# Two graph-attention layers: the order of work in the last rounds of pairs

## What was changed

SyncE issues the six loads of the put-off inputs at the start of the slot of pair 118, no longer at its end. GpSimd adds their bias behind the normalising and the value bias of its slots, three in the slot of pair 118 before `finish`, three in that of pair 120. TensorE computes the scores of pairs 124/125 and 126/127 one slot earlier, between the two V tiles. The residuals and outputs of pairs 120 to 123 move from the slot of pair 124 to the slots that follow those pairs by one. In the last slot one of the two earlier projections moves behind the value mix, and ScalarE and VectorE take the last two pairs' y one by one, with a residual between them.

```diff
--- before.py
+++ after.py
@@ -418,6 +418,8 @@
                 if switch(s, LOOPS, GROUP + 2):
                     sp.wait_ge(wv_low, 2 * s.layer + 3)
                     load_w(s.layer + 1, P1)
+                if s.at(0) == OWN - 2 * BOTH:
+                    end_res()
                 if s.has(LOAD):
                     for plus in range(LOAD, LOAD + BOTH):
                         next_x(s, plus)
@@ -435,13 +437,8 @@
                     for plus in range(BOTH):
                         output(s, plus)
                         next_res(s, plus + BOTH)
-                if s.at(0) == OWN - 2 * BOTH:
-                    end_res()
-                if s.at(0) == SLOTS - 2 * BOTH:
-                    for plus in range(-2 * BOTH, BOTH):
-                        output(s, plus)
-                if s.at(0) == SLOTS - BOTH:
-                    for plus in range(BOTH):
+                if s.at(0) >= OWN:
+                    for plus in range(-BOTH, BOTH if s.at(0) == SLOTS - BOTH else 0):
                         output(s, plus)
 
             run_slots(sp, slots, peel=1)
@@ -535,25 +532,23 @@
                 par = 1 - (s.k // GROUP) % 2
                 tiles = NEXT_TILES[s.p // BOTH]
                 more = s.has(s.tile_pair(tiles[0]))
-                def earlier_projections():
-                    if s.has(-BOTH):
-                        if s.fixed and s.j == 0 and s.k == BOTH:
-                            pe.wait_ge(wp_low, 2 * s.layer + 2)
-                        for plus in range(-BOTH, 0):
-                            pe.wait_ge(yl_kept, s.count(plus + 1) + YL_CREDIT)
-                            pe.wait_ge(v_copied, s.count(plus + BOTH + 1))
-                            project(s, plus)
-
-                if more:
-                    earlier_projections()
-                if s.has(BOTH):
+                def earlier_projection(plus):
+                    pe.wait_ge(yl_kept, s.count(plus + 1) + YL_CREDIT)
+                    pe.wait_ge(v_copied, s.count(plus + BOTH + 1))
+                    project(s, plus)
+
+                if s.has(-BOTH):
+                    if s.fixed and s.j == 0 and s.k == BOTH:
+                        pe.wait_ge(wp_low, 2 * s.layer + 2)
+                    earlier_projection(-2)
+                    if s.at(0) < SLOTS - BOTH:
+                        earlier_projection(-1)
+                if s.at(0) < OWN:
                     if s.p == GROUP - BOTH:
                         pe.wait_ge(qk_kept, s.tiles(TILES - 1))
                     pe.wait_ge(masked, s.count(BOTH))
                     pe.sem_inc(passed, 1)
                     scores(s, BOTH)
-                if not more:
-                    earlier_projections()
 
                 if more:
                     if tiles[0] == TILES:
@@ -575,6 +570,8 @@
                 mix(0)
                 mix(1).then_inc(pv_done, 1)
 
+                if s.at(0) == SLOTS - BOTH:
+                    earlier_projection(-1)
                 if s.has(BOTH):
                     if switch(s, LOOPS, GROUP + 2):
                         pe.wait_ge(wv_low, 2 * s.layer + 4)
@@ -584,6 +581,12 @@
                         else:
                             pe.wait_ge(z_copied, s.count(plus - BOTH + 1) + ZS_CREDIT)
                         values(s, plus + BOTH)
+                        if plus == 0 and OWN - BOTH <= s.at(0) < SLOTS - 2 * BOTH:
+                            if s.at(0) == OWN - BOTH:
+                                pe.wait_ge(qk_kept, s.tiles(TILES - 1))
+                            pe.wait_ge(masked, s.count(2 * BOTH))
+                            pe.sem_inc(passed, 1)
+                            scores(s, 2 * BOTH)
 
             run_slots(pe, slots, peel=1)
             last = Slot(LAYERS - 1, LOOPS, UNROLL - BOTH)
@@ -673,14 +676,14 @@
                 for i, t in enumerate(tiles):
                     if more:
                         keep_qk(t, par, s.pair(s.tile_pair(t))[0], s.tiles(t))
-                    if i < BOTH and not more:
+                    if i < BOTH and s.has(BOTH):
+                        exp(s, BOTH + i)
+                    if i < BOTH and OWN <= s.at(0) < SLOTS - BOTH:
                         if s.at(i - BOTH) == OWN:
                             act.wait_ge(xt_kept, SLOTS)
                             for b in range(2):
                                 act.wait_ge(t_stored[b], LOADED * (PAIRS // 2 + 1))
                         copy_z(s, i - BOTH)
-                    if i < BOTH and s.has(BOTH):
-                        exp(s, BOTH + i)
                     if switch(s, LOOPS, 0) and i == 1:
                         act.wait_ge(qk_done, TILES * (PAIRS // GROUP * (s.layer + 1) - 1) + KT)
                         split_w(s.layer + 1, K0)
@@ -689,8 +692,13 @@
                         act.wait_ge(qk_done, TILES * PAIRS // GROUP * (s.layer + 1))
                         split_w(s.layer + 1, Q0)
                         split_w(s.layer + 1, Q1)
+                if s.at(0) == SLOTS - BOTH:
+                    copy_z(s, -2)
                 act.wait_ge(pv_done, s.both(1))
                 for i in range(BOTH):
+                    if s.at(i) == SLOTS - 1:
+                        copy_z(s, -1)
+                        act.wait_ge(yl_kept, s.count(i) + YL_CREDIT)
                     nc.scalar.copy(by_graph(y_h[i]), ps_y[:, :, i, :, :]).then_inc(yh_kept, 1)
                 for plus in range(BOTH, 2 * BOTH):
                     if s.has(plus):
@@ -824,10 +832,12 @@
                 nc.vector.bn_aggr(mean_var[b][:], stats[:]).then_inc(var_ready, 1)
 
             def keep_yl(s):
-                dve.wait_ge(yh_kept, s.count(BOTH))
                 for i in range(BOTH):
+                    dve.wait_ge(yh_kept, s.count(i + 1 if s.at(0) == SLOTS - BOTH else BOTH))
                     nc.vector.tensor_tensor(by_graph(y_l[i]), ps_y[:, :, i, :, :], by_graph(y_h[i]).bitcast(FP32),
                                             ALU.subtract).then_inc(yl_kept, 1)
+                    if s.at(i) == SLOTS - BOTH:
+                        residual(s, -BOTH)
 
             def residual(s, plus):
                 add_residual(s, plus)
@@ -839,11 +849,11 @@
                     dve.wait_ge(s_done, s.both(2))
                     shift_both(s, BOTH)
                     sum_both(s, BOTH)
-                    if s.at(0) >= OWN:
+                    if s.at(0) == SLOTS - 2 * BOTH:
                         keep_yl(s)
                     dve.wait_ge(shuffled, s.both(1, MOVES))
                     transpose_both(s, BOTH)
-                if s.at(0) < OWN:
+                if s.at(0) != SLOTS - 2 * BOTH:
                     keep_yl(s)
                 if s.has(XA):
                     for plus in range(XA, XA + BOTH):
@@ -856,12 +866,10 @@
                 if s.at(0) < OWN - BOTH:
                     for plus in range(BOTH):
                         residual(s, plus)
-                if s.at(0) == SLOTS - 2 * BOTH:
-                    for plus in range(-2 * BOTH, 0):
+                if OWN <= s.at(0) < SLOTS - BOTH:
+                    for plus in range(-BOTH, 0):
                         residual(s, plus)
                 if s.at(0) == SLOTS - BOTH:
-                    residual(s, -2)
-                    keep_yl(s)
                     for plus in range(-1, BOTH):
                         residual(s, plus)
 
@@ -925,8 +933,6 @@
                         pool.wait_ge(res_loaded[plus], s.ring(plus, 2))
                         nc.gpsimd.tensor_tensor(x_res[plus][:], x_res[plus][:], b_p[:, s.layer, :],
                                                 ALU.add).then_inc(xb_ready, 1)
-                if s.at(0) == OWN - BOTH:
-                    end_bias(range(ENDING // 2, ENDING))
                 if s.has(BOTH):
                     for plus in range(BOTH, 2 * BOTH):
                         normalise(s, plus)
@@ -938,19 +944,18 @@
                         split_low(s.layer + 1, Q1, wq_low)
                     for plus in range(BOTH, 2 * BOTH):
                         add_v_bias(s, plus)
+                if s.at(0) == OWN - 2 * BOTH:
+                    pool.wait_ge(end_loaded, ENDING * LOADED)
+                    end_bias(range(ENDING // 2))
+                if s.at(0) == OWN - BOTH:
+                    end_bias(range(ENDING // 2, ENDING))
                 if switch(s, LOOPS, GROUP):
                     split_low(s.layer + 1, V0, wv_low)
                 if s.at(0) < OWN - BOTH:
                     for plus in range(BOTH):
                         finish(s, plus)
-                if s.at(0) == OWN - 2 * BOTH:
-                    pool.wait_ge(end_loaded, ENDING * LOADED)
-                    end_bias(range(ENDING // 2))
-                if s.at(0) == SLOTS - 2 * BOTH:
-                    for plus in range(-2 * BOTH, 0):
-                        finish(s, plus)
-                if s.at(0) == SLOTS - BOTH:
-                    for plus in range(-BOTH, BOTH):
+                if s.at(0) >= OWN:
```

(1 more changed line is left out.)

## What the kernel has to compute

```python
def layer(x, Wqkv, bqkv, Wproj, bproj, adj):      # b=128, n=64, e=512, h=16, dh=32
    qkv = (x @ Wqkv + bqkv).reshape(b, n, 3, h, dh)
    q, k, v = jnp.transpose(qkv, (2, 0, 3, 1, 4))
    mask = adj + jnp.eye(n, dtype=adj.dtype) > 0
    scores = jnp.einsum('bhnd,bhmd->bhnm', q, k) * scale
    scores = jnp.where(mask[None, None], scores, jnp.finfo(scores.dtype).min)
    attn = jax.nn.softmax(scores, axis=-1)
    y = jnp.einsum('bhnm,bhmd->bhnd', attn, v)
    y = jnp.transpose(y, (0, 2, 1, 3)).reshape(b, n, e)
    return y @ Wproj + bproj
x = _layernorm(x + layer(x, ...layer 0..., adj), axis=-1)
x = _layernorm(x + layer(x, ...layer 1..., adj), axis=-1)
```

## Where the time went without the edit

| | before |
|---|---|
| time, median of 3 | 1693.09 us |
| time of the profiled execution | 1692.4 us |
| span in the profile | 1690.5 us |
| TensorE busy | 1658.2 us (98%) |
| VectorE busy | 1320.7 us (78%) |
| GpSimd busy | 882.3 us (52%) |
| ScalarE busy | 606.3 us (36%) |
| share of TensorE in the chain that ended last | 97% |

### Profiler output for the unedited kernel

How to read it: one execution, slowest core, us unless ns; L and a number is a source line. 1 busy time by engine, 2 the same in 40 slices (tenths; PEclk the granted TensorE clock), 3 DMA queues, 4 the chain that set the end, 5 groups by cost and what they waited for, 6 DMA issues and landing times.

```text
span 1690.5 us, 54220 instructions
## 1 busy us (share of the span) xinstructions
PE 1658.2 (98%) x22528; PEld 1327.5 (79%) x22528; DVE 1320.7 (78%) x1608; ACT 606.3 (36%) x913; POOL 882.3 (52%) x912
## 2 busy tenths in 40 slices
PE   7999999999999999999999999999999999999986
PEld 6888887778888788888787888788778878888865
DVE  3888788788787787887888777777777778788666
ACT  4343333333333333334443333333333333333322
POOL 2455555554554554556666545445445455554455
PEclk9999999999999999999999999999999999999998
DMA  6344445434444444464654334334433443343333
GB/s 213 74 126 129 114 117 147 114 114 134 118 126 124 124 130 114 124 175 116 163 148 117 102 97 112 108 89 107 114 95 102 112 104 101 101 107 96 79 92 95
DMA packets 126572, 197.52 MB, mean 117 GB/s; under 512 B 19344, under 2 KB 60304, under 8 KB 126352
## 3 DMA queue, kind: packets, MB, share of 16 engines
q1 hardware_dynamic: 126352, 194.14, 42.0%
HBM read 76.62 MB, written 50.33 MB: 75 GB/s over the span
## 4 chain that ended last, share of the span: by engine, by line
PE 97%; POOL 1%; DMA 1%; DVE 1%; issue 0%; ACT 0%; SPq 0%; POOLq 0%; DVEq 0%
PE ps_d L456 30%; PE ps_d L458 28%; PE ps_d L457 28%; PE ps_s L477 6%; PE ps_y L495 5%; POOL w_stage L920 0%; DMA w_stage<-hidden 0%; POOL e_s L876 0%; DMA w_stage<-wqkv 0%; POOL x_res L926 0%; DVE xt_l L765 0%; SPq L392 0%; DVE stats L820 0%; DVE y_l L829 0%; DVE wqk_l L776 0%
## 5 line engine op out<-in xcount | busy, mean ns | idle before, releaser
L456 PE MATMUL ps_d<-xt_h,wqk_l 128*128 128x512 f32 x1024 | 409.7, 400 | 9.5 <-DVE xt_l L765 9.5
L458 PE MATMUL ps_d<-xt_h,wqk_h 128*128 128x512 f32 x1024 | 408.8, 399 | 0.0
L457 PE MATMUL ps_d<-xt_l,wqk_h 128*128 128x512 f32 x1024 | 404.2, 395 | 0.0
L876 POOL TENSOR_TENSOR e_s<-e_s,row_inv 128x1024 f32<-128x1024 f32 x128 | 241.2, 1906 | 117.2 <-DVE row_inv L738 117.1
L882 POOL TENSOR_TENSOR v_s<-v_s,b_v 128x512 f32<-128x512 f32 x128 | 167.6, 1311 | 230.8 <-ACT v_s L622 230.7
L926 POOL TENSOR_TENSOR x_res<-x_res,b_p 128x512 f32<-128x512 f32 x122 | 194.1, 1592 | 130.0 <-DMA x_res<-x 68.3
L765 DVE TENSOR_TENSOR xt_l<-x_in,xt_h 128x512 fp32r<-128x512 f32 x128 | 170.6, 1337 | 115.1 <-ACT xt_h L605 114.5
L741 DVE STREAM_TRANSPOSE t_p<-e_s 128x512 f32<-128x512 f32 x256 | 167.0, 690 | 89.7 <-POOL e_s L876 89.6
L456 PEld LDWEIGHTS ps_d<-xt_h,wqk_l 128*128 128x128 f32 x1024 | 192.6, 188 | 56.5 <-DVE xt_l L765 9.5
L457 PEld LDWEIGHTS ps_d<-xt_l,wqk_h 128*128 128x128 f32 x1024 | 192.9, 188 | 46.9
L458 PEld LDWEIGHTS ps_d<-xt_h,wqk_h 128*128 128x128 f32 x1024 | 193.0, 188 | 44.9
(11 more groups left out here) (51 smaller groups left out, 2172.5 us busy)
## 6 DMA issues: line engine op xcount, KB each, us to landing
p_t<-t_p SPq DMA_DIRECT2D x512, 128.0 KB, 2.4
x_in<-x_t SPq DMA_DIRECT2D x64, 256.0 KB, 3.5
x_res<-x SPq DMA_DIRECT2D x64, 256.0 KB, 2.8
hidden<-z_s SPq DMA_DIRECT2D x64, 256.0 KB, 2.0
hidden_t<-z_t SPq DMA_DIRECT2D x64, 256.0 KB, 2.2
x_in<-hidden_t SPq DMA_DIRECT2D x256, 64.0 KB, 2.1
x_res<-hidden SPq DMA_DIRECT2D x58, 256.0 KB, 2.9
out<-z_s SPq DMA_DIRECT2D x58, 256.0 KB, 2.1
```

What stands on the lines that cost most here:

```text
L456: nc.tensor.matmul(ps, lhs_l(t), rhs_h(t), start=(t == 0), stop=False)
L457: nc.tensor.matmul(ps, lhs_h(t), rhs_l(t), start=False, stop=False)
L458: last = nc.tensor.matmul(ps, lhs_h(t), rhs_h(t), start=False, stop=(t == KT - 1))
L876: nc.gpsimd.tensor_tensor(e, e, row_inv[b][:].unsqueeze(2).to_broadcast([P, H, NODES]), ALU.mult).then_inc(normed, 1)
```

## A guess before measuring

TensorE was taken to bound the kernel, 1658.2 of 1690.5 us busy, with only its gaps to win. About 10 us won less about 3 us given back made 7 us net: 1686.3 us, range 1682.5 to 1689.8.

## Timing with the edit

New time over old: 0.9941, so faster.

The changed kernel takes 1682.34 us (median of 4, 1681.49 to 1683.04), and the kernel before 1692.76 us beside it, 10.4 us less. The ratio of the runs is 0.9941, with a 95% interval of 0.9928 to 0.9954. The forecast was 6.8 us less. The profiled execution took 1682.62 us, its span is 1680.8 us.

What follows compares the result with a forecast made beforehand.

Steps and rivals of the forecast that it cites:

- The first stall: TensorE's 6.3 us wait for one projection, behind GpSimd's late normalising; normalising starts near 1614, about 12 us earlier, and the stall goes.
- The clock: TensorE's granted clock, 0.73 in the ten us behind the first stall; about 2 us of slow clock go.
- what is given back: Around the last mix: some 4 us wait for its shuffled tile, a projection or two at low clock; about 3 us lost.
- the tail behind the last projection: End of the kernel, after TensorE's last projection: stays near 7 us.
- The 1.9 us filled by a projection: After the last value mix: one projection fills the 1.9 us left of TensorE's 8.2 us of waits.
- The scores and the residuals: Earlier scores let VectorE start softmax while TensorE works; the last two softmaxes, four residuals between them, end after TensorE runs dry.

## Review

### Why the prediction was right on the side and too small by a third

**The cause.** The gain comes from issuing the six loads of the put-off inputs at the start of the slot of pair 118 and not at its end, and so from GpSimd not waiting for them. With the loads moved alone the kernel took 1684.41 us against 1692.39, 8.0 us less; with the loads and the bias moved it took 1683.23 us, 9.2 us less; with every other part of the change but these two it took 1691.83 us, 0.6 us less and within the uncertainty of none. Before, GpSimd waited 8.78 us for the loads in its queue and then biased eight tiles ahead of the normalising on which the next transposes, low parts of y and projection wait. TensorE stood still 6.3 us for that, and the granted clock from 1630 to 1640 us, around the end of this stall, was 0.73; after the change that stretch has 1.00 and no gap.

**The first stall (forecast right).** The prediction said that normalising would start near 1614 and the stall of 6.3 us would go with its slow clock. It started at 1613.10, and the stall is gone.

**The clock (about right).** The prediction counted about 2 us for the slow clock behind the first stall. In the timeline of TensorE before, the projection behind that stall starts slowly:

```profile
1632.03 0.80 PE L456 MATMUL ps_d<-wp_h,y_l 128*128 128x512 f32 x1 [6.33 <-DVE y_l L829]
...
1635.56 0.39 PE L458 MATMUL ps_d<-wp_h,y_h 128*128 128x512 f32 x1
1635.79 0.40 PE L456 MATMUL ps_d<-wp_h,y_l 128*128 128x512 f32 x1
```

Eight matmuls took 3.53 us here, from the first start to the ninth, where eight at the fast step of 0.234 us take 1.87: 1.7 us. After the waits of the last mix, eleven matmuls took 4.80 us before, and eight took 3.15 us after; counted in the same way, that is 2.2 us lost before and 1.3 us after. The clock gave back about 2.6 us in all.

**The step that failed: what is given back.** The prediction took 3 us of its 10 off again (7 us were left, put on record as 6.8) for what the change would cost: a wait of some 4 us before the last mix, and a slow clock behind it. That wait came, with 5.4 us. But the kernel before stands still for nearly as long around its mixes, 5.2 us, and the prediction named these 5.2 us without taking them off. They are three waits in the timeline of TensorE before:

```profile
1618.17 0.21 PE L495 MATMUL ps_y<-p_t,v_s 64*32 64x64 f32 x1 [1.03 <-issue]
...
1668.91 1.50 PE L495 MATMUL ps_y<-p_t,v_s 64*32 64x64 f32 x104 [2.01 <-issue]
1672.58 0.65 PE L495 MATMUL ps_y<-p_t,v_s 64*32 64x64 f32 x24 [2.16 <-issue]
```

So 2.0 us stand ahead of the last mix, and 3.2 us are breaks within two mixes. After the change the wait ahead of the last mix is 3.4 us longer, near what was forecast, and the breaks are gone, which was not: together 0.2 us more. The last projections had run at the slow clock before as well, and lose 0.9 us less after. Also new are 0.9 us of waits for ScalarE's copies, and the tail behind the last projection grew from 7.4 to 8.0 us, near the 7 us forecast. In place of 3 us, then, 1.1 us of waits and 0.6 us of tail were given back, with 0.9 us of clock won. The sum by the two traces is 13.4 less 6.3 us of TensorE's waits and 2.6 us of clock, 9.7 us, against 9.3 us by which the way from the mix of pairs 120/121 to the last projection shortened (67.5 to 58.2 us, by the ends of the last matmul).

**The 1.9 us filled by a projection (wrong).** The prediction counted on the projection behind the last mix to fill the time in which y is copied and split. The 1.9 us wait did go. But with both projections ahead of the mix again, the kernel took 1681.71 us, 10.0 us less than the kernel before beside it, where the change took 10.4 us less: a difference within the uncertainty. Its stretch from the mix of pairs 120/121 to the end was 0.9 us shorter. The wait ahead of the mix fell from 5.4 to 2.6 us, since 2.8 us of projection run in it. The work only changed from one wait to another.

**The scores and the residuals.** With the scores of the last two slots put back, the kernel took 1684.95 us and the way from the mix of pairs 120/121 to the end was 2.1 us longer in the profile. With the residuals, layer norms and outputs of pairs 120 to 123 back in one slot the last mix started 2.5 us sooner, and the time, 1682.78 us, was no better. The last two softmaxes do stand in VectorE's chain, as the prediction said. But of the four residuals that it put between them, only two stand there, those of pairs 120 and 121:

```profile
1635.96 1.25 DVE L837 TENSOR_TENSOR y_l<-ps_y,y_h 128x512 fp32r<-128x512 f32 x2
1637.14 0.67 DVE L823 TENSOR_TENSOR x_res<-z_s,x_res 128x512 f32<-128x512 f32 x1
...
1639.51 0.69 DVE L828 BATCH_NORM_STATS2 stats<-x_res 128x6 f32<-128x512 f32 x1
1640.35 0.18 DVE L832 BATCH_NORM_AGGREGATE mean_var<-stats 128x2 f32<-128x6 f32 x1
1640.45 1.23 DVE L726 TENSOR_TENSOR e_s<-ps_s,mask 128x1024 f32<-128x1024 f32 x1
```

In this timeline of VectorE after, the two residuals begin at 1637.14, behind the low parts of y, and the softmaxes of the last two pairs 3.3 us later, at 1640.45. The other two residuals start at 1654.37, behind the last transposes. All that the change does beside loads and bias comes to little: the kernel with loads and bias alone is 0.9 us slower than the change by the medians, which were not taken side by side, and 0.5 us faster by the profiled stretch. These runs do not give that difference a sign.

**What stays open.** How the 9.2 us of loads and bias divide between the two is only half settled: the loads alone gave 8.0 us, and the 1.2 us between the medians lie within overlapping intervals. The 1.0 us by which the profiled execution was ahead before the mix of pairs 120/121 has no cause that was tried. The break in the last mix goes with the place of the residuals, since putting these back alone brought 1.8 us of it back; by what way was not tried.

### What to carry to other kernels

A load that is issued behind the waits of its queue comes as late as they do, and the engine that waits for it holds up everything behind it in its own order: here six loads issued 27 us sooner brought 8.0 us. Issue such a load as soon as its buffer is free, ahead of the queue's next waits. When a forecast charges a change with waits that will come, take off those that stand in the same stretch before; only the difference counts, here 0.2 us of 5.4. Fill a gap with work that has no other gap to run in: a projection taken out of one wait to fill another brought nothing here.

### What the runs showed that was not expected

VectorE and GpSimd slow each other down in one combination. In the changed kernel the subtraction of the row maxima that starts at 1627.12 took 2.33 us, and its like 1.23 us, while GpSimd's three biases took 4.79 us, which took 3.77 before. The timeline of VectorE after shows it:

```profile
1623.47 1.23 DVE L737 TENSOR_TENSOR e_s<-e_s,row_max 128x1024 f32<-128x1024 f32 x1
1624.61 1.22 DVE L726 TENSOR_TENSOR e_s<-ps_s,mask 128x1024 f32<-128x1024 f32 x1
1625.86 1.22 DVE L733 TENSOR_REDUCE row_max<-e_s 128x16 f32<-128x1024 f32 x1
1627.12 2.33 DVE L737 TENSOR_TENSOR e_s<-e_s,row_max 128x1024 f32<-128x1024 f32 x1
```

The mask addition, which reads one input from PSUM, kept its time beside GpSimd's addition of a value bias, and the maximum, which reads one input, beside the first of the three biases. With the loads alone moved a subtraction was slowed twice (2.29 and 2.33 us), and GpSimd's first three biases took 4.81 us. Who pays is not always the same: with the loads and the bias moved alone GpSimd's three biases took 4.84 us and the subtraction beside them 1.36 us. In the changed kernel the bias beside a softmax costs VectorE's chain 1.1 us; what that does to the time was not tried. The Trainium skill, GPSIMD Engine Reference, section Specifications, names contention of GpSimd's SBUF interfaces with VectorE's instructions that have two SBUF inputs; this trace agrees, 2.33 us beside 1.23.

The last mix breaks off for 1.8 to 2.7 us after 104 or 117 of its 128 matmuls in the kernel before and in the three variants that do the residuals of pairs 120 to 123 behind the last transposes, and in none of the four other kernels. The trace names no releaser, but it shows a DMA transfer of 16 KB at each break, in the queue that the profile calls `q8 instruction`. In the kernel before that transfer runs from 1670.00 to 1671.30, the matmuls stop at 1670.41 and go on at 1672.58. In all four breaks they go on 1.3 to 1.5 us after the transfer ended, and likewise after the break of 1.03 us in the mix of pairs 120/121 before. In the other four kernels no such transfer begins in the last mix. So TensorE probably waits for its instructions there. Putting the residuals back in one slot leaves TensorE's program as it is in the change; the transfer comes at 1659.28 then, after the shuffles' first issue at 1651.09, and in the changed kernel at 1652.14, ahead of theirs at 1653.95. That it waits for the shuffles is a guess from these times and was not tried. Such a transfer does not break every mix in which it begins (one at 1645.10 in the changed kernel broke none).
